# Lag attention on one core: ScalarE copies the next unit's first two correlations ahead of the last softmax share of the present unit

**Trace summary.** The page is one execution under the profiler, slowest core; times in us unless marked ns, Lnnn a source line. Parts: engine busy times, 40 slices in busy tenths (PEclk is TensorE's granted clock), DMA queues, the critical chain, the costliest instruction groups (busy, mean ns, idle before and its releaser), DMA issues. The chain is left out here.

```text
span 1352.2 us, 20935 instructions
## 1 busy us (share of the span) xinstructions
PE 1237.9 (92%) x6442; PEld 845.7 (63%) x6442; DVE 748.6 (55%) x1962; ACT 552.2 (41%) x1046; POOL 571.9 (42%) x945
## 2 busy tenths in 40 slices
PE   4799999999878999999999998999999999958886
PEld 2354544445435854458878787888888898635443
DVE  2878787787854680025433333444454444368885
ACT  2556666665533400023322222232222322169894
POOL 5666878787643001013221121523212231068884
PEclk8999999999988899999999999999999999979998
DMA  5210212302004502226778775535334331131111
GB/s 198 94 63 32 94 62 89 145 31 109 1 1 163 211 1 87 67 92 245 265 235 279 252 251 171 187 95 125 111 109 125 94 95 63 63 71 47 62 62 78
DMA packets 52484, 156.27 MB, mean 116 GB/s; under 512 B 5952, under 2 KB 16192, under 8 KB 52288
## 3 DMA queue, kind: packets, MB, share of 16 engines
q1 hardware_dynamic: 39152, 113.46, 23.6%
q0 software_dynamic: 13264, 41.95, 10.9%
HBM read 112.93 MB, written 45.61 MB: 117 GB/s over the span
## 5 line engine op out<-in xcount | busy, mean ns | idle before, releaser
L1306 PEld LDWEIGHTS ex_bank<-ex_xT,ex_gu 128*112 128x112 f32 x1248 | 140.4, 177 | 24.9 <-issue 24.0
L1306 PE MATMUL ex_bank<-ex_xT,ex_gu 128*112 128x128 f32 x1248 | 143.7, 273 | 2.4 <-issue 1.5
L44 PE MATMUL xa_bank<-fT_high,M_hi 128*128 128x256 f32 x512 | 143.5, 280 | 0.0
L46 PE MATMUL xa_bank<-fT_high,M_lo 128*128 128x256 f32 x512 | 142.6, 278 | 0.0
L45 PE MATMUL xa_bank<-fT_low,M_hi 128*128 128x256 f32 x512 | 142.5, 278 | 0.0
L52 PE MATMUL la_bank<-la_osum,la_tab 128*128 128x512 f32 x256 | 120.9, 617 | 23.2 <-POOL la_osum L302 23.0
L1170 POOL TENSOR_TENSOR ex_small<-listed,ex_small 128x1 int32<-128x1 int32 x42 | 15.4, 366 | 226.4 <-DVE Wk L1248 226.3
L302 POOL TENSOR_TENSOR la_osum<-la_oprod 128x512 f32<-128x512 f32 x64 | 80.1, 1272 | 70.8 <-DVE la_oprod L549 70.8
L52 PEld LDWEIGHTS la_bank<-la_osum,la_tab 128*128 128x128 f32 x256 | 47.7, 196 | 85.5 <-issue 48.6
L44 PEld LDWEIGHTS xa_bank<-fT_high,M_hi 128*128 128x128 f32 x512 | 96.1, 188 | 0.2
L46 PEld LDWEIGHTS xa_bank<-fT_high,M_lo 128*128 128x128 f32 x512 | 96.2, 188 | 0.0
(11 more groups left out here) (301 smaller groups left out, 2869.3 us busy)
## 6 DMA issues: line engine op xcount, KB each, us to landing
produced<-Wk SPq DMA_DIRECT2D x39, 512.0 KB, 4.2
ex_gu<-in_gate_up SPq DMA_DIRECT2D x16, 896.0 KB, 6.9
X<-in_x SPq DMA_DIRECT2D x8, 1024.0 KB, 7.3
la_v_raw<-in_ctx SPq DMA_DIRECT2D x16, 512.0 KB, 4.0
produced<-la_zeros SPq DMA_DIRECT2D x16, 512.0 KB, 4.8
normal<-rt_xn SPq DMA_DIRECT2D x16, 512.0 KB, 5.2
fT<-in_ctx_T SPq DMA_DIRECT2D x8, 1024.0 KB, 5.6
xa_f<-in_ctx SPq DMA_DIRECT2D x8, 1024.0 KB, 5.0
```

The costliest lines, as they stand in the source:

```text
L44: pe.matmul(out, a[0], b[0], start=first, stop=False)
L46: return pe.matmul(out, a[1], b[0], start=False, stop=last)
L1306: m = pe.matmul(bank[half][0:INTER, 0:P], gu[:, slot, at:at + INTER], xT[:, k, :], start=(k == 0), stop=(k == KD - 1))
```

**Starting point.**

- timed runs: 1354.71, 1362.46, 1359.41 us; median 1359.41
- profiled execution: 1354.26 us, span 1352.2 us
- busy over the span: PE 92%, PE weight load 63%, DVE 55%, POOL 42%, ACT 41%
- granted TensorE clock, mean: 0.974

**Computes.**

```python
x = x + jnp.tanh(g_xattn[0]) * _autocorrelation(_layernorm(x), ctx, ctx)   # H = 8 heads of 128 channels

def _autocorrelation(Q, K, V):
    ...                                             # q, k, v: (B, H, L=256, d=128)
    corr = ifft(fft(q) * conj(fft(k))).real         # correlation at each lag, per channel
    topk = int(2 * np.log(L))                       # 11
    w, idx = jax.lax.top_k(corr.transpose(0, 1, 3, 2), topk)
    w = jax.nn.softmax(w, axis=-1)
    for i in range(topk):
        g = jnp.minimum(idx[:, :, None, :, i] + pos, L - 1)
        out = out + w[:, :, None, :, i] * jnp.take_along_axis(v, g, axis=2)
```

**Change tried.** On ScalarE, within a step, the copy of the next unit's first two correlations is issued before the last share (`c` = 3) of the present unit instead of behind it. The second copy and everything else keep their place; no instruction is added or taken away.

```diff
                 if now:
                     share(now[0], 2)
                     exponent(now[0], 3)
+                if after:
+                    lags_out(after[0], 0)
+                if now:
                     share(now[0], 3)
                 if after:
-                    lags_out(after[0], 0)
                     lags_out(after[0], 1)
                 if now:
                     weights_out(now[0])
```

**Predicted.** The prediction took the ring of four in-order engines to bound the lag attention, so what a moved instruction waits for counts: 15 steps x 1.0 us = 15 us on 1359.4, some 1373 us, between 1366 and 1380.

**After the run.** Change in run time: +0.94%.

The changed kernel takes 1367.3 us (median of 11 runs, 1363.45 to 1369.85), the kernel before in the same comparison 1354.7 us (11 runs, 1349.21 to 1362.46). The ratio is 1.0094, with a 95% interval of 1.0072 to 1.0115. The profiled execution took 1363.45 us with a span of 1361.5 us. No instruction is new and the busy times stand almost still (PE 1234.4 us against 1237.9, ACT 552.1 against 552.2), so the loss isn't in work that was added.

A forecast was written before the change was run, and what follows sets the result against it.

The forecast's parts named there:

- The main cause: ScalarE's last share, put behind the copy, must wait for TensorE and the copy: it ends some 1.65 us later.
- the forecast had 0.67 us: Between GpSimd's fold and TensorE's transposes: 0.67 us of the late share's delay is hidden.
- Nothing was gained by the early copy: ScalarE's copy, already idle 0.64 us for TensorE, can't start earlier; VectorE's lag search gets its correlations no sooner.
- The delay is passed on in full: From TensorE's transposes on, nothing hides the delay; ScalarE's exponential and all behind it come 1.0 us later, in 15 steps.
- the forecast's 1.0 us: TensorE's transposes of the weights start near 144.5 instead of 143.51, 1.0 us later per step.
- Its other count, 13 steps: GpSimd's wait for the share is recorded 13 times, giving 13 us if the steps at the ends are spared.
- The objection: TensorE's 1.47 us slack before positions takes the delay in every second unit: 7 us lost, 1366 us; within 0.5%, chance 0.10.
- the sum: Over the lag attention's steps: 15 steps x 1.0 us = 15 us, on 1359.4.

**Why the prediction was right, and what it left out.**

The forecast was 1373 us, from 1366 to 1380, slower, by a loss of 13 to 15 us; measured were 1367.3 us against 1354.7, a loss of 12.6 us. The forecast was added to 1359.4 us, the median of the first three runs; 4.7 of the 5.7 us between forecast and measurement are that starting point.

**The main cause, as forecast.** ScalarE works in order. The copy of the next unit's correlations that was moved ahead can't start until TensorE has them, and the last softmax share behind it was ready earlier; so the share inherits the copy's wait. It starts 1.64 us later than before, relative to the copy, and with it GpSimd's fold of the shares; 0.55 us of that had been spare ahead of TensorE (the forecast had 0.67 us, and left out the 0.14 us from the end of the fold to TensorE's start), and TensorE's turn of the weights comes 1.0 to 1.1 us later (2.61 us behind the copy instead of 1.52). With the share made by VectorE instead, and the copy left in its early place with the same 2.27 us of waiting, the kernel took 1356.5 us, 2.2 us over the kernel before: nearly the whole loss goes with the share's delay, and the copy's own place costs nothing that shows. With both copies ahead of the share, it became 1403.9 us.

**Nothing was gained by the early copy, as forecast.** It had been waiting 0.64 us for TensorE in its old place and waits 2.28 us in the new one.

**The delay is passed on in full, as forecast, in each of 15 steps.** With GpSimd's folds of the queries held back in both kernels, so that none of them meets VectorE's first masked product of a unit (below), the kernel before took 341.4 us from the first turn of weights to the last and the changed kernel 357.3, 15.85 us more. The first step between turns lost 1.02 us and each of the next 13 lost 1.06 to 1.15; the last lost 0.33, since the last unit has no copy ahead of its share. The fifteenth late turn is the very first one, for which TensorE waits 0.85 us. So the forecast's 1.0 us was 0.1 us small. Its other count, 13 steps because GpSimd's wait is recorded 13 times, was a misreading: those rows end at 350 us, and over the whole stage the kernel before has 16 such waits.

**The objection fails for another reason than forecast.** It was that TensorE's idle time of 1.47 us ahead of its positions (the products that give the output rows) would take up the delay in every second unit. That idle time stood at 1.12 to 1.48 us in 7 of the steps of the kernel before, and with the folds held back it was 0.34 us or less there: it came from the held product below and was no slack of TensorE's own. Where 1.66 us of it were left, in the first step, 1.02 us were lost all the same.

**What the sum left out: 2 us of stall went away, and the last step ran faster.** The forecast carried VectorE's first masked product of each unit (the exponentials kept for the 11 largest lags) through unchanged. In the kernel before it took over 1.5 us in 7 of the steps, because one of GpSimd's folds of the queries had started at nearly the same time, within 0.05 us, and 0.42 us in most others. The delay moves it into the middle of the fold before, where it takes 0.79 to 0.93 us in 14 of the 15 steps. Over the 16 units these products took 15.0 us before and 12.95 after: 2.05 us back. In the last step TensorE has stood idle for 7.8 us and begins at a granted clock of 0.50 (1.2 GHz) in both kernels; its group of 8 matmuls there took 5.70 us instead of 6.23, with a granted clock of 0.80 behind its first 3 us against 0.66; with the folds held back it went the other way, from 5.26 to 5.52, so the two pairs differ by 0.8 us there. 15.85 - 2.05 - 0.8 is 13.0, and the 15 steps grew by 12.8 us in the trace. That is why the loss per step looked like 0.4 us in some and 1.6 in others, though the delay was nearly the same in each. That 12.6 us came out so near to the 13 of the forecast is luck: a count that was wrong and two terms that were missing happen to agree. A product that is held longer in the old order than in the new hides part of the delay; the longer fourth products of a unit (11.7 us in sum against 10.7) don't count, as ScalarE's last share waits for the copy and not for them.

The Trainium skill, page "SBUF — State Buffer", section "Who interferes with whom", says that a VectorE instruction with two SBUF inputs contends with a GpSimd instruction that reads SBUF; its section "SBUF: two separate sides" says that whichever of the two starts first has the shared ports for the whole instruction. The trace agrees in the lengths: the product reads two SBUF tiles and took 1.52 us when it came 0.04 us behind a fold, 0.42 us when it came 0.04 us ahead of it, and the fold then took 1.51 us instead of 1.27. Two products recorded 0.02 to 0.03 us ahead of a fold took 1.58 and 1.59 us; which of the two was really first there the trace doesn't show.

**What to carry to other kernels.**

In an engine's queue, put the instruction that waits longest behind those that are ready: an instruction moved ahead gains nothing if something else releases it, and all that is behind it inherits its wait. When a delay or a gain is the same in each round of a pipeline but the rounds change unevenly, look for one instruction whose duration differs from round to round; here it was a two-input VectorE product against a GpSimd fold, and keeping them apart by one semaphore wait made the kernel before 0.5% faster (1347.3 us against 1354.3).

**What the runs showed of the hardware.**

- A VectorE product of two 128x256 SBUF tiles (0.42 us) took up to 1.59 us beside a GpSimd sum of 128x512 (1.27 us) that started within 0.05 us of it, and 0.86 us where it started 0.7 us behind the sum. Products of 128x512 that read one factor from PSUM (L549, each 0.68 to 0.69 us beside GpSimd sums of that size) and the searches beside the folds (0.41 to 0.43 us) showed no such lengthening.
- Idle time on TensorE of 0.92 us ahead of the turn left the granted clock at 1.00 each time. In the run with both copies ahead, 2.61 to 2.64 us of it were followed by a lower clock in 12 of 15 steps (0.62 and 0.81 in two stretches of 3 us behind one of them; shares of 2.4 GHz, so between its two levels of 1.2 and 2.4), and the 8 matmuls there took up to 5.29 us instead of 3.60; in the other three steps the clock stayed at 1.00. That made the loss about 10 us larger than the later share and the held products do, which the expectation had not foreseen.
- Executions of one kernel differ with the mean granted clock of the whole span: of the kernel before, ten at 0.972 to 0.975 average 1356.0 us, thirteen at 0.978 to 0.981 average 1352.2.
